# Masked attention of layer L2: GpSimd clears half of the exponentials, TensorE adds the mask to the other half of the scores

## Chip, cores and metric

One NeuronCore of a Trainium2 chip runs the whole program. The metric is the device time of one execution in microseconds (us); the kernel before has a median of 3147.22 us in 3 runs.

## What is computed

The program is a stack of eight stages on `x` of shape (4, 512, 256) with a context `ctx_1024` of shape (4, 1024, 256): four layers, each an attention and a feed-forward part. Only the attention of layer L2 is touched: 16 heads of 16 dimensions, 512 queries, 1024 keys, batch of 4, with a mask that is the same for all batches and heads.

```python
logits = jnp.einsum('bhqd,bhkd->bhqk', q, k) * SCALE
mask = attn_mask[None, None, :, :]            # mask_SxS2_bk0, (512, 1024)
masked = jnp.where(mask, logits, -1000000000.0)
weights = jax.nn.softmax(masked, axis=-1)
weights = weights * mask.astype(weights.dtype)
denom = jnp.maximum(weights.sum(axis=-1, keepdims=True), 1e-09)
weights = weights / denom
out = jnp.einsum('bhqk,bhkd->bhqd', weights, v)
...
x = x + out @ Wo.T                            # x enters through a layer norm
```

## The kernel before

`head_attention` is built twice: for L1 (biased, no mask; its tiles are named L1a_) and for L2 (masked; L2a_). Four heads form a group, `G = 4` groups form a batch, so there are `SLOTS = 16` slots, slot s being batch s // 4 and group s % 4. A slot has 16 steps w: step 4u + j takes the pair u of key tiles (key tile 2u + kk, 128 keys each, kk = 0 or 1) for head j of the group. The engines meet only in semaphores; the order on each engine is fixed by a table, `script`, of (step, priority, job), that TensorE (PE) and VectorE (DVE) both walk.

In each step PE makes the scores of 128 keys x 512 queries for kk = 0 and 1 (`scores_of`, L1227, each followed in L2 by a matmul of the identity with the mask tile `biask`, L1230, that adds -2^30 where a key is hidden). ScalarE (ACT) turns the pair into exponentials `ex` (L1295, 128 x 1024), of which there are `NE = 8` buffers. In every second step PE multiplies values with exponentials of four heads (`products`, L1242, four matmuls), accumulating in bank O; the values have a column of ones, so that O also holds the sums.

The exponent needs the maximum of the scores, which is found one slot ahead: two more score matmuls per step (L1174, "max" jobs), each in one of the three banks of the queue V, from which DVE takes the maximum with the mask added (L1366). When a slot's 32 maxima are there, `negate` on DVE makes their negatives in three bf16 parts with five tiny instructions (L1326 to L1330), PE turns them (the "neg" job, L1179) and they go to the rows of `qst` that enter the next slot's scores. V is first in, first out: PE can fill a bank only when DVE has emptied the one three jobs earlier.

The rest is done between these steps. k, q, xT and v jobs make the next batch's keys, queries and values; GpSimd (POOL) splits each k or q chunk into three bf16 parts (`split`, L984 to L990, four instructions on 128 x 1024), the queue of SyncE (SP) stores them to DRAM (`store`, L1009) and loads them stacked (`stack_keys` L1018, `stack_queries` L1028, six DMAs each). At a slot's end ACT copies O to `osb` (L1282), SP spreads the sums (`take_sums`, L1041), DVE inverts them ("invert", L1356), SP brings the inverses back over DRAM (L1046, L1051) and POOL multiplies them in (`divided`, L1141 to L1146). POOL also normalises the rows of a later batch (`rows`, L1132).

Of the kernel before, what the change touches and what calls it, by code (L numbers as in the profile page):

```python
# [868 lines left out]
def head_attention(K, name, scale, biased, masked):  # L869
# [15 lines left out]

    first, script, visits = [], [], {}
# [10 lines left out]
    for b in range(1, B):  # L897
        start = UNITS * G * (b - 1)
        script += [(start + 2 + 6 * m + h, 2, ("k", b, m, h)) for m in range(DT) for h in range(2)]
        script += [(start + 4 + f, 2, ("xT", b, f)) for f in range(DT)] + [(start + 11 + m, 2, ("q", b, m)) for m in range(DT)]  # L900
    for b in range(B):
# [4 lines left out]
        for q in range(QT):  # L906
            script.append((UNITS * G * (b + 1) + (13 + q if b < B - 1 else 7), 2, ("y", b, q)))
# [16 lines left out]
    with ExitStack() as c:  # L924
# [16 lines left out]
        if masked:  # L941
            mraw = ex[:, :, :].rearrange("p e n -> p (e n)")[:, 0:QT * SK // 4].bitcast(U8).rearrange("p (q n) -> p q n", q=QT)
            biasq = sb(c, pre + "biasq", [P, QT, SK], BF16); biask = sb(c, pre + "biask", [P, KT, S], BF16)
# [9 lines left out]
        inv_s, ones_in = sem(pre + "inverse_ready"), sem(pre + "ones_in")  # L953
# [12 lines left out]
        def buffers(chunk):  # L966
            return whole[USES[chunk]]
# [10 lines left out]
        def split(eng, chunk, chain):  # L978
# [4 lines left out]
            hi, mid, lo = three[:, 0, :], three[:, 1, :], three[:, 2, :]  # L983
            chain.mark(eng.tensor_copy(hi, f))  # L984
            chain.wait()
            chain.mark(eng.tensor_tensor(f, f, hi, ALU.subtract))
            chain.wait()
            chain.mark(eng.tensor_copy(mid, f))
            chain.wait()
            eng.tensor_tensor(lo, f, mid, ALU.subtract).then_inc(parts_of(chunk)[0], 1)  # L990
            eng.wait_ge(*parts_of(chunk))

# [4 lines left out]
        with nc.Block() as block:  # L997
            @block.sync
            def _(sp):
# [80 lines left out]
                for s in range(SLOTS - 1):  # L1080
# [22 lines left out]
            def _(pool):  # L1103
# [24 lines left out]
                def rows(b):  # L1128
                    V.wait_full(pool, 0, at["xT", b - 1, DT - 1])
                    for k in range(QT):  # L1130
# [16 lines left out]

                rows(1)
                for s in range(SLOTS + 1):
# [13 lines left out]
            def _(pe):  # L1163
# [52 lines left out]
                def scores_of(w):  # L1216
# [8 lines left out]
                    for kk in range(2):  # L1225
                        kt = 2 * u + kk
                        mm = pe.matmul(scores[w % 2][:, kk, :], kst[0:ROWS + 3, h, kt * P:(kt + 1) * P],  # L1227
                                       qst[0:ROWS + 3, h, :], start=True, stop=not masked)
                        if masked:
                            mm = pe.matmul(scores[w % 2][:, kk, :], identb[:], biask[:, kt, :], start=False, stop=True)  # L1230
                    mm.then_inc(s_full, 1)

                def products(s, u, kk):
                    g = s % G
                    if u == 0 and kk == 0 and s:
                        pe.wait_ge(o_free, s)
                    if u % 2 == 0 and kk == 0:
# [2292 lines left out]
```

## Time and profile before

| | |
|---|---|
| runs | 3146.82, 3147.22 and 3158.6 us, median 3147.22 |
| profiled execution | 3142.89 us, of which the span is 3141.1 us |
| PE busy | 2796.9 us, 89% of the span |
| DVE, ACT, POOL busy | 1526.3, 1142.2 and 853.5 us |
| L2 attention, steps of its 16 slots | from 1422.5 us (first exponential) to 2006.6 us (last copy of O) |
| L1 attention, the same without a mask | 498.2 us to 966.7 us |

Times in rows are us from the start of the span, durations in groups are ns. A busy PE is one whose pipelined matmuls overlap, so its work is read from the distance of starts.

### The profile page before, as it was taken

The numbers are of one execution on the slowest core, as the hardware profiler recorded it, in microseconds if no ns is written. First come the engines' busy times: TensorE is split into PE (matmuls) and PEld (weight loads), VectorE is DVE, ScalarE is ACT, GpSimd is POOL, SyncE is SP. The second block draws the span as 40 slices with busy tenths as digits, with TensorE's granted clock in tenths as the row PEclk, the third lists the DMA queues.
The fourth block names the chain that finished last, engine by engine and source line by source line (L and its number), as shares of the span: only waits on it lengthen the run. The fifth ranks groups of instructions, "written<-read, shape, count | busy, mean of one in ns | idle before, by whom it ended". The sixth has DMA issues, their size and how long they took to land. (4 is left out here: it accounts for less than half of the span.)

```text
span 3141.1 us, 42969 instructions
## 1 busy us (share of the span) xinstructions
PE 2796.9 (89%) x14983; PEld 1674.4 (53%) x15036; DVE 1526.3 (49%) x3810; ACT 1142.2 (36%) x2197; POOL 853.5 (27%) x732
## 2 busy tenths in 40 slices
PE   8999868999996899968999999729899999969998
PEld 5555422333333799923333333317655656659997
DVE  4222467877883111177777777271265555440111
ACT  1122322645654233203444444422155444423332
POOL 2000013123101333322121200013257465533332
PEclk9999987999997899969999999859899999979998
DMA  3000024432312899743232230152300000029997
GB/s 119 0 1 1 8 60 80 61 71 54 66 22 62 289 320 322 245 110 76 38 65 45 55 50 5 56 219 37 98 7 4 4 1 1 1 98 338 321 319 213
DMA packets 226227, 309.44 MB, mean 99 GB/s; under 512 B 33060, under 2 KB 176444, under 8 KB 226012
## 3 DMA queue, kind: packets, MB, share of 16 engines
q1 hardware_dynamic: 205516, 273.12, 30.6%
q0 software_dynamic: 20496, 33.57, 4.6%
q8 instruction: 121, 1.98, 0.3%
q14 instruction: 94, 0.77, 0.1%
HBM read 259.10 MB, written 46.66 MB: 97 GB/s over the span
## 5 line engine op out<-in xcount | busy, mean ns | idle before, releaser
L1366 DVE CUSTOM_DVE_ANT_0 PS<-PS,L2a_biasq 128x512 f32<-128x512 f32 x512 | 346.2, 711 | 124.3 <-PE PS L1174 124.0
L1295 ACT ACTIVATE L2a_ex<-PS 128x1024 f32<-128x1024 f32 x256 | 261.4, 1025 | 315.0 <-PE PS L1230 309.5
L1369 DVE TENSOR_REDUCE L1a_mx<-PS 128x1 f32<-128x512 f32 x512 | 326.2, 683 | 55.3 <-PE PS L1174 52.2
L1295 ACT ACTIVATE L1a_ex<-PS 128x1024 f32<-128x1024 f32 x256 | 254.5, 1023 | 235.6 <-PE PS L1227 234.7
L3177 POOL TENSOR_SCALAR L3a_sm<-L3a_sm,L3a_rs 128x128 f32<-128x128 f32 (+3 forms) x256 | 273.9, 1093 | 190.0 <-DVE L3a_rs L3420 185.2
L1227 PE MATMUL PS<-L2a_qst,L2a_kst 99*128 99x512 bf16 x512 | 199.1, 389 | 7.2 <-DMA L2a_qst<-L2a_nT 3.7
L1174 PE MATMUL PS<-L1a_kst,L1a_qst 96*128 96x512 bf16 x512 | 185.7, 399 | 13.7 <-DMA L1a_qst<-L1a_q_parts 12.4
L1174 PE MATMUL PS<-L2a_kst,L2a_qst 96*128 96x512 bf16 x512 | 184.9, 402 | 7.7 <-DVE L2a_mx L1366 5.4
L1230 PE MATMUL PS<-L2a_biask,identb 128*128 128x512 bf16 x459 | 176.7, 385 | 0.0
L1901 ACT ACTIVATE L1f_hT<-PS,L1f_b 128x128 f32<-128x128 f32 x312 | 89.3, 368 | 220.5 <-PE PS L1859 220.5
L1901 ACT ACTIVATE L3f_hT<-PS,L3f_b 128x128 f32<-128x128 f32 x312 | 89.3, 368 | 189.4 <-PE PS L1859 189.3
L1227 PE MATMUL PS<-L1a_qst,L1a_kst 99*128 99x512 bf16 x512 | 153.3, 382 | 4.2 <-DMA L1a_qst<-L1a_nT 4.0
L1859 PEld LDWEIGHTS PS<-L3f_xgT,L3f_w 128*128 128x128 f32 x1248 | 148.2, 195 | 3.4 <-DMA L3f_w<-in_L_ffn_expert_w_dram 1.5
L1859 PEld LDWEIGHTS PS<-L1f_xgT,L1f_w 128*128 128x128 f32 x1248 | 147.7, 195 | 3.5 <-DMA L1f_w<-in_L_ffn_w_dram 1.5
L1859 PE MATMUL PS<-L3f_xgT,L3f_w 128*128 128x128 f32 x1248 | 148.6, 278 | 1.1 <-DMA L3f_w<-in_L_ffn_expert_w_dram 1.1
L1859 PE MATMUL PS<-L1f_xgT,L1f_w 128*128 128x128 f32 x1248 | 148.2, 278 | 1.1 <-DMA L1f_w<-in_L_ffn_w_dram 1.1
L1174 PEld LDWEIGHTS PS<-L1a_kst,L1a_qst 96*128 96x128 bf16 x512 | 49.5, 97 | 177.3 <-DVE L1a_mx L1369 109.7
L3328 ACT ACTIVATE L3a_sm<-L3a_sm,L3a_nmx 128x128 f32<-128x128 f32 (+3 forms) x256 | 141.3, 557 | 5.3 <-DVE L3a_nmx L3414 5.2
L1242 PE MATMUL PS<-L1a_ex,L1a_v 128*32 128x512 f32 x1024 | 136.2, 604 | 7.8 <-ACT L1a_osb L1282 7.2
L1917 DVE TENSOR_SCALAR L1f_yo<-PS,L1f_slot_gate 128x256 f32<-128x256 f32 x39 | 18.9, 484 | 251.8 <-PE PS L1869 251.8
L1917 DVE TENSOR_SCALAR L3f_yo<-PS,L3f_slot_gate 128x256 f32<-128x256 f32 x39 | 18.9, 484 | 251.8 <-PE PS L1869 244.2
L1869 PE MATMUL PS<-L3f_w,L3f_hT 128*128 128x256 f32 x624 | 141.0, 379 | 0.0
(579 smaller groups left out, 4956.5 us busy)
## 6 DMA issues: line engine op xcount, KB each, us to landing
L1f_w<-in_L_ffn_w_dram SPq DMA_DIRECT2D x78, 1024.0 KB, 8.1
L3f_w<-in_L_ffn_expert_w_dram SPq DMA_DIRECT2D x78, 1024.0 KB, 8.0
L1a_kst<-L1a_k_parts SPq DMA_DIRECT2D x96, 128.0 KB, 4.5
L2a_kst<-L2a_k_parts SPq DMA_DIRECT2D x96, 128.0 KB, 4.2
L2f_w<-in_L_ffn_fc1s_dram SPq DMA_DIRECT2D x8, 1024.0 KB
L2f_w<-in_L_ffn_fc2s_dram SPq DMA_DIRECT2D x8, 1024.0 KB
L1a_k_parts<-L1a_parts SPq DMA_DIRECT2D x8, 768.0 KB, 3.5
L1a_qst<-L1a_q_parts SPq DMA_DIRECT2D x96, 64.0 KB, 5.2
```

What stands on the lines that cost most here:

```text
L1174: mm = pe.matmul(o, qst[0:ROWS, h, q * P:(q + 1) * P], kst[0:ROWS, h, half * 512:(half + 1) * 512], start=True, stop=True)
L1227: mm = pe.matmul(scores[w % 2][:, kk, :], kst[0:ROWS + 3, h, kt * P:(kt + 1) * P], qst[0:ROWS + 3, h, :], start=True, stop=not masked)
L1230: mm = pe.matmul(scores[w % 2][:, kk, :], identb[:], biask[:, kt, :], start=False, stop=True)
L1242: mm = pe.matmul(O[32 * j:32 * j + CW, :], v[:, g, kt, j, :], ex[:, (4 * u + j) % NE, kk * 512:(kk + 1) * 512], start=(kt == 0), stop=(kt ...
L1295: act.activation(ex[:, n % NE, :], scores[w % 2], ACT.Exp, scale=scale).then_inc(s_exp, 1)
L1366: ins = dve.tensor_tensor_reduce(o, o, biasq[:, q, half * 512:(half + 1) * 512], 1.0, -3e38, ALU.add, ALU.max, mx[:, q, h, half:half + 1])
L1369: ins = dve.reduce_max(mx[:, q, h, half:half + 1], o, AX.X)
L1859: mm = pe.matmul(PS[:, H_BANK[j % 2][m // 4], (m % 4) * P:(m % 4 + 1) * P], w1[:, j % SETS, k, m * P:(m + 1) * P], xgT[:, j % 2, k * P:(k ...
L1869: mm = pe.matmul(PS[:, Y_BANK[j % 2], 0:D], hT[:, j % 2, k, :], w2[:, j % SETS, k, :], start=(k == 0), stop=(k == FT - 1))
L1901: ins = act.activation(hT[:, j % 2, m, :], PS[:, H_BANK[j % 2][m // 4], (m % 4) * P:(m % 4 + 1) * P], M["act_fn"], bias=b1f[:, ds(e * FT + ...
L3177: pool.tensor_scalar(p, p, rs[:, i % 3, u, q:q + 1], None, ALU.mult).then_inc(pn_s, 1)
L3328: act.activation(p, p, ACT.Exp, bias=nmx[:, i % 3, u, q:q + 1], scale=SCALE, accum_out=su[:, i % 3, u, q:q + 1]).then_inc(exp_s, 1)
```

## The change

In L2 alone the even key tiles (kk = 0) get no mask matmul any more: `biask` keeps only the odd tiles. Instead POOL multiplies the exponentials of the even tiles, seen as int32, with a tile `keeps` of ones and zeros: one instruction for two heads, 128 x 2 x 512, eight per slot and 128 in all. PE multiplies the odd tile of a pair first and waits for POOL's semaphore before the even one. POOL's splits are cut into two pieces and put, as the divisions and the rows, between these instructions. The k, xT and q jobs of a batch begin one slot earlier for batches 2 and 3, the second k chunk and q come later in their slots, and y jobs three steps later. ACT's copy of O moves one exponential ahead. DVE bounds the sums by 1e-9 from below before it inverts them. SP's queue is written anew.

```diff
+    def first_group(b):
+        return G * (b - 1) - (1 if masked and b > 1 else 0)
+    def has_chunk(s, n):
+        return [b for b in range(1, B) if first_group(b) == s - n]
...
-        start = UNITS * G * (b - 1)
-        script += [(start + 2 + 6 * m + h, 2, ("k", b, m, h)) for m in range(DT) for h in range(2)]
-        script += [(start + 4 + f, 2, ("xT", b, f)) for f in range(DT)] + [(start + 11 + m, 2, ("q", b, m)) for m in range(DT)]
+        start = UNITS * first_group(b)
+        script += [(start + 2 + (11 if masked else 6) * m + h, 2, ("k", b, m, h)) for m in range(DT) for h in range(2)]
+        script += [(start + 4 + f, 2, ("xT", b, f)) for f in range(DT)]
+        script += [(start + (24 if masked else 11) + m, 2, ("q", b, m)) for m in range(DT)]
...
-                visits[UNITS * s + 4 * u + 5 + 2 * kk] = (s, u, kk)
+                visits[UNITS * s + 4 * u + 5 + 2 * kk] = (s, u, 1 - kk if masked else kk)
...
+                for s in range(SLOTS - 1 if masked else 0):
+                    g = s % G
+                    for b in has_chunk(s, 2):
+                        store(3 * b + 2)
+                    if s == 2:
+                        stack_keys(G)
+                        stack_queries(G)
+                    if g != 1 and s and s + G - 1 < SLOTS:
+                        stack_keys(s + G - 1)
+                        stack_queries(s + G - 1)
+                    if s:
+                        take_sums(s - 1)
+                        bring_inverses(s - 1)
+                    for n in range(2):
+                        for b in has_chunk(s, n):
+                            store(3 * b + n)
+                    if g == 1 and s > 1 and s + G - 1 < SLOTS:
+                        stack_keys(s + G - 1)
+                        stack_queries(s + G - 1)
+                    negated(s + 1)
...
+                def keep(s, u, p):
+                    pool.wait_ge(s_exp, UNITS * s + 4 * u + 2 * p + 2)
+                    n = 4 * u % NE + 2 * p
+                    e = ex[:, n:n + 2, 0:512].bitcast(I32)
+                    pool.tensor_tensor(e, e, keeps[:, u, None, :].broadcast_to([P, 2, S]), ALU.mult).then_inc(kept_s, 1)
...
+                for s in range(SLOTS if masked else 0):
+                    for u in range(4):
+                        keep(s, u, 0)
+                        keep(s, u, 1)
+                        for b in has_chunk(s, 0):
+                            if u == 0:
+                                split_high(pool, 3 * b, chain)
+                            if u == 1:
+                                split_low(pool, 3 * b, chain)
+                            if u == 3:
+                                split_high(pool, 3 * b + 1, chain)
+                        for b in has_chunk(s, 1):
+                            if u == 0:
+                                split_low(pool, 3 * b + 1, chain)
+                            if u == 1:
+                                split_high(pool, 3 * b + 2, chain)
+                            if u == 3:
+                                split_low(pool, 3 * b + 2, chain)
+                        if u == 2 and s:
+                            divided(s - 1)
+                        if s % G == 2 and s // G + 2 < B and u in (1, 3):
+                            rows(s // G + 2, range(u - 1, u + 1))
...
                         mm = pe.matmul(scores[w % 2][:, kk, :], kst[0:ROWS + 3, h, kt * P:(kt + 1) * P],
-                                       qst[0:ROWS + 3, h, :], start=True, stop=not masked)
-                        if masked:
-                            mm = pe.matmul(scores[w % 2][:, kk, :], identb[:], biask[:, kt, :], start=False, stop=True)
+                                       qst[0:ROWS + 3, h, :], start=True, stop=not masked or kk == 0)
+                        if masked and kk:
+                            mm = pe.matmul(scores[w % 2][:, kk, :], identb[:], biask[:, u, :], start=False, stop=True)
...
+                    if masked and kk == 0:
+                        pe.wait_ge(kept_s, 8 * s + 2 * u + 2)
...
-                    if s and n == 4:
+                    if s and n == (3 if masked else 4):
                         take(s - 1)
...
-                                dve.tensor_copy(biask[:, kt, :], PS[:, 4 + kt % 4, :].bitcast(BF16)[:, 0:S]).then_inc(mk_s, 1)
+                                turned = PS[:, 4 + kt % 4, :].bitcast(BF16)[:, 0:S]
+                                if kt % 2:
+                                    dve.tensor_copy(biask[:, kt // 2, :], turned).then_inc(mk_s, 1)
+                                else:
+                                    dve.tensor_scalar(keeps[:, kt // 2, :], turned, -1.0, None, ALU.is_ge).then_inc(mk_s, 1)
...
+                        if masked:
+                            do(dve.tensor_scalar(sums[:, s % 2, :], sums[:, s % 2, :], 1e-9, None, ALU.max))
                         dve.reciprocal(inv[:, s % 2, :], sums[:, s % 2, :]).then_inc(inv_s, 1)
```

On POOL, before, around the end of batch 0 and the start of batch 1 (L2a_kf and L2a_parts are a chunk and its bf16 parts, L2a_osb the copied O, L2a_rb the inverses):

```order
L1143 TENSOR_TENSOR L2a_rb<-L2a_osb,L2a_rb 128x512
L1146 TENSOR_TENSOR L2a_aT<-L2a_aT,L2a_rb 128x512
L1132 TENSOR_SCALAR L2a_xn<-X,L2a_mv,L2a_rstd 128x256 x4
L1141 TENSOR_TENSOR L2a_aT<-L2a_osb,L2a_rb 128x512
L984 CAST L2a_parts<-L2a_kf 128x1024
L986 TENSOR_TENSOR L2a_kf<-L2a_kf,L2a_parts 128x1024
L988 CAST L2a_parts<-L2a_kf 128x1024
L990 TENSOR_TENSOR L2a_parts<-L2a_kf,L2a_parts 128x1024
```

On POOL, of the changed kernel, from u = 1 of slot 8, in which the last chunk is split, into slot 10 (L2a_keeps is the tile of ones and zeros):

```order
L1186 TENSOR_TENSOR L2a_ex<-L2a_ex,L2a_keeps 128x2x512 x2
L991 CAST L2a_parts<-L2a_kf 128x1024
L993 TENSOR_TENSOR L2a_kf<-L2a_kf,L2a_parts 128x1024
L1186 TENSOR_TENSOR L2a_ex<-L2a_ex,L2a_keeps 128x2x512 x2
L1177 TENSOR_TENSOR L2a_rb<-L2a_osb,L2a_rb 128x512
L1180 TENSOR_TENSOR L2a_aT<-L2a_aT,L2a_rb 128x512
L1186 TENSOR_TENSOR L2a_ex<-L2a_ex,L2a_keeps 128x2x512 x2
L998 CAST L2a_parts<-L2a_kf 128x1024
L1000 TENSOR_TENSOR L2a_parts<-L2a_kf,L2a_parts 128x1024
L1186 TENSOR_TENSOR L2a_ex<-L2a_ex,L2a_keeps 128x2x512 x6
L1175 TENSOR_TENSOR L2a_aT<-L2a_osb,L2a_rb 128x512
L1186 TENSOR_TENSOR L2a_ex<-L2a_ex,L2a_keeps 128x2x512 x8
```

Two multiplications stand between any two other pieces of work, and a split is now two pieces.

On SP, before, from the store of the last chunk of batch 1 (slot 1) to the sums of slot 1 (taken in slot 2):

```order
L1009 DMA L2a_q_parts<-L2a_parts 128x6x512
L1041 DMA L2a_sums<-L2a_osb 32x1x16 x4
L1018 DMA L2a_kst<-L2a_k_parts 16x4x1024 x6
L1028 DMA L2a_qst<-L2a_q_parts 16x4x512 x6
L1046 DMA L2a_inverses<-L2a_inv 128x16
L1051 DMA L2a_rb<-L2a_inverses 16x512 x4
L1035 DMA L2a_qst<-L2a_nT 1x4x512 x3
L1018 DMA L2a_kst<-L2a_k_parts 16x4x1024 x6
L1028 DMA L2a_qst<-L2a_q_parts 16x4x512 x6
L1041 DMA L2a_sums<-L2a_osb 32x1x16 x4
```

On SP, of the changed kernel, slot 2 from its start:

```order
L1023 DMA L2a_q_parts<-L2a_parts 128x6x512
L1032 DMA L2a_kst<-L2a_k_parts 16x4x1024 x6
L1042 DMA L2a_qst<-L2a_q_parts 16x4x512 x6
L1032 DMA L2a_kst<-L2a_k_parts 16x4x1024 x6
L1042 DMA L2a_qst<-L2a_q_parts 16x4x512 x6
L1055 DMA L2a_sums<-L2a_osb 32x1x16 x4
```

In slot 2 the store and 24 loads now stand ahead of the sums of slot 1, where 12 loads stood.

## Rows read from the trace of the kernel before

**Rows 1.** Busy time of each engine in a stretch of about one batch
```profile
core 0: us, PE busy (x) PEld busy (x) DVE busy (x) ACT busy (x) POOL busy (x), PEclk, DMA share, GB/s
1566.00:1713.00 147.00, 141.07 (x740) 55.57 (x745) 107.22 (x296) 65.80 (x67) 31.45 (x22) 0.99 0.28 53
```

**Rows 2.** Costliest groups: busy us, mean ns of one | idle before, releaser
```profile
L1366 DVE CUSTOM_DVE_ANT_0 PS<-PS,L2a_biasq 128x512 f32<-128x512 f32 x512 | 346.2, 711 | 124.3 <-PE PS L1174 124.0
L1295 ACT ACTIVATE L2a_ex<-PS 128x1024 f32<-128x1024 f32 x256 | 261.4, 1025 | 315.0 <-PE PS L1230 309.5
...
L1230 PE MATMUL PS<-L2a_biask,identb 128*128 128x512 bf16 x459 | 176.7, 385 | 0.0
```

**Rows 3.** Two steps in order of time: start us, us, engine, line
```profile
1473.71 1.07 PE L1242 MATMUL PS<-L2a_ex,L2a_v 128*32 128x512 f32 x8
...
1477.43 1.07 PE L1242 MATMUL PS<-L2a_ex,L2a_v 128*32 128x512 f32 x8
...
1479.31 0.38 PE L1230 MATMUL PS<-L2a_biask,identb 128*128 128x512 bf16 x1
1479.53 0.59 PE L1174 MATMUL PS<-L2a_kst,L2a_qst 96*128 96x512 bf16 x2
```

**Rows 4.** POOL: a split in order of time, then two groups kept apart by shape
```profile
1433.53 1.04 POOL L984 CAST L2a_parts<-L2a_kf 128x1024 bf16<-128x1024 f32 x1 [35.78 <-DVE L2a_kf L1386]
1434.65 2.13 POOL L986 TENSOR_TENSOR L2a_kf<-L2a_kf,L2a_parts 128x1024 f32<-128x1024 f32 x1
1436.85 1.04 POOL L988 CAST L2a_parts<-L2a_kf 128x1024 bf16<-128x1024 f32 x1
...
L1121 POOL TENSOR_TENSOR X<-X,L1a_bo 128x1024 f32<-128x1024 f32 x4 | 9.4, 2348 | 23.2 <-PE PS L1174 23.0
...
L2043 POOL TENSOR_TENSOR L2f_ge<-L2f_xT 128x512 f32<-128x512 bf16 x4 | 7.1, 1776 | 38.3 <-DVE L2f_xT L2243 38.3
```

**Rows 5.** DVE's negation in slot 10, beside POOL, in order of time
```profile
1827.51 1.28 POOL L1143 TENSOR_TENSOR L2a_rb<-L2a_osb,L2a_rb 128x512 f32<-128x512 f32 x1 [25.55 <-DMA L2a_rb<-L2a_inverses]
1827.66 1.16 DVE L1327 TENSOR_TENSOR L2a_nsp<-L2a_nm 128x16 bf16<-128x16 f32 x1
...
1828.86 0.18 DVE L1328 TENSOR_TENSOR L2a_nr<-L2a_nm,L2a_nsp 128x16 f32<-128x16 f32 x1
1828.87 1.29 POOL L1146 TENSOR_TENSOR L2a_aT<-L2a_aT,L2a_rb 128x512 f32<-128x512 f32 x1
1829.07 1.12 DVE L1329 TENSOR_TENSOR L2a_nsp<-L2a_nr 128x16 bf16<-128x16 f32 x1
1830.23 0.18 DVE L1330 TENSOR_TENSOR L2a_nsp<-L2a_nr,L2a_nsp 128x16 bf16<-128x16 f32 x1
...
1831.20 0.39 PE L1179 MATMUL PS<-identb,L2a_nsp 128*12 128x128 bf16 x4 [2.12 <-DVE L2a_mx L1366]
```

**Rows 6.** PE at the neg job of slots 9 and 11, then its waits, 1420 to 2006
```profile
1796.95 0.39 PE L1179 MATMUL PS<-identb,L2a_nsp 128*12 128x128 bf16 x4 [0.18 <-DVE L2a_mx L1366]
...
1866.06 0.39 PE L1179 MATMUL PS<-identb,L2a_nsp 128*12 128x128 bf16 x4 [1.11 <-DVE L2a_mx L1366]
...
PE PS L1179 <- DVE L2a_mx L1366: 19.7, 14, 2.4
PE PS L1179 <- DVE L2a_nsp L1330: 3.0, 1, 3.0
```

**Rows 7.** A cast of DVE alone, and one while POOL works
```profile
1359.21 0.69 DVE L984 CAST L2a_parts<-L2a_kf 128x1024 bf16<-128x1024 f32 x1
...
1369.03 2.14 POOL L990 TENSOR_TENSOR L2a_ex<-L2a_ex 128x1024 bf16<-128x1024 f32 x1
...
1370.24 1.47 DVE L984 CAST L2a_parts<-L2a_kf 128x1024 bf16<-128x1024 f32 x1
```

**Rows 8.** The stretch behind the neg job of slot 12, granted clock third from last
```profile
1900.00:1905.00 5.00, 4.40 (x18) 1.75 (x23) 3.30 (x11) 1.31 (x2) 0.00 (x0) 0.66 0.01 4
```

**Rows 9.** SP's queue and POOL: loads, sums, a store and who waits for it
```profile
1538.07 2.66 SPq L1018 DMA_DIRECT2D L2a_kst<-L2a_k_parts  x6
1540.83 2.71 SPq L1028 DMA_DIRECT2D L2a_qst<-L2a_q_parts  x6
1549.40 2.48 SPq L1041 DMA_DIRECT2D L2a_sums<-L2a_osb  x4
...
1608.23 0.44 SPq L1009 DMA_DIRECT2D L2a_k_parts<-L2a_parts  x1
...
1611.93 1.04 POOL L984 CAST L2a_parts<-L2a_kf 128x1024 bf16<-128x1024 f32 x1 [4.91 <-DMA L2a_k_parts<-L2a_parts]
```

More of the change, by code:

```diff
@@ L1079, in _ @@
                     stack_queries(s)
-                for s in range(SLOTS - 1):
+                for s in range(SLOTS - 1 if masked else 0):
[18 more added lines that the diff above has]
+                    negated(s + 1)
+                for s in range(0 if masked else SLOTS - 1):
                     b, g = s // G, s % G
@@ L1126, in _, with rows @@
                 pool.wait_ge(rstd_s, 2)
-                def rows(b):
+                def rows(b, tiles=range(QT)):
                     V.wait_full(pool, 0, at["xT", b - 1, DT - 1])
-                    for k in range(QT):
+                    for k in tiles:
                         n = b * QT + k
@@ L1146, in divided @@
                     pool.tensor_tensor(aT[:, g // 2, :], aT[:, g // 2, :], rb[:, 1, :], ALU.add).then_inc(at_s, 1)
-                rows(1)
-                for s in range(SLOTS + 1):
+                def keep(s, u, p):
[3 more added lines that the diff above has]
+                    pool.tensor_tensor(e, e, keeps[:, u, None, :].broadcast_to([P, 2, S]), ALU.mult).then_inc(kept_s, 1)
+                rows(1)
+                if masked:
+                    pool.wait_ge(mk_s, 2 + KT)
+                for s in range(SLOTS if masked else 0):
[20 more added lines that the diff above has]
+                            rows(s // G + 2, range(u - 1, u + 1))
+                for s in range(SLOTS if masked else 0, SLOTS + 1):
+                    if masked:
+                        divided(s - 1)
+                        continue
                     b, g = s // G, s % G
@@ L1234, in products @@
                     g = s % G
-                    if u == 0 and kk == 0 and s:
+                    early = kk == (1 if masked else 0)
+                    if u == 0 and early and s:
                         pe.wait_ge(o_free, s)
-                    if u % 2 == 0 and kk == 0:
+                    if u % 2 == 0 and early:
                         V.wait_done(pe, 0, at["v", s // G, g // 2, u // 2])
                     pe.wait_ge(s_exp, UNITS * s + 4 * u + 4)
+                    if masked and kk == 0:
+                        pe.wait_ge(kept_s, 8 * s + 2 * u + 2)
                     kt = 2 * u + kk
@@ L1242, in products @@
                         mm = pe.matmul(O[32 * j:32 * j + CW, :], v[:, g, kt, j, :], ex[:, (4 * u + j) % NE, kk * 512:(kk + 1) * 512],
-                                       start=(kt == 0), stop=(kt == KT - 1), skip_group_check=True)
-                    if kk:
+                                       start=(u == 0 and early), stop=(u == 3 and not early), skip_group_check=True)
+                    if not early:
                         mm.then_inc(pv_s, 1)
```

24 lines of the change are left out of this document (15 added, 9 removed).

## The prediction

> **What bounds the kernel now.** First the busy times by stretch: over a stretch of the L2 attention of about one batch PE is busy 141.07 of 147 us at a granted clock of 0.99, DVE 107.22, ACT 65.80 and POOL 31.45 [rows 1]. Then the groups: ACT waits for PE before its exponentials (309.5 us in all), DVE waits for PE before its maxima (124.0 us), and PE's mask matmuls wait for nobody [rows 2]. So PE is the bound in these 584 us (1422.5 to 2006.6), and work taken off it counts until something else ends last. Then the steps in order of time: two consecutive steps without a job of another kind take 1477.43 - 1473.71 = 3.72 us, and a mask matmul moves the next start by 1479.53 - 1479.31 = 0.22 us [rows 3]. Last, where PE does wait: nearly only at the neg job, 15 times, 19.7 + 3.0 = 22.7 us in sum [rows 6]. That is the place that decides this change, and the rows of the negation show why.
>
> **What the change removes.** 256 of the 512 mask matmuls (one per step, 16 steps, 16 slots) at 0.218 us each, the unrounded 0.22: **-55.8 us**. A pair of light steps falls from 3.72 to 3.28 us. DVE needs two maxima per step, and in the group a maximum takes 711 ns, so at most 1.42 us of a step of 1.64; ACT needs 1.025 [rows 2]. Neither becomes the bound by its work alone.
>
> **POOL's 128 multiplications.** No row has an int32 multiplication on POOL. The nearest by size and kind is the f32 subtraction of 1024 elements per partition: 2.13 us, 2.20 from its start to the next start; with a broadcast operand 2.35 us [rows 4]. The dearest per element is 1.776 us for 512, so 3.55 us for 1024 [rows 4]. I take 2.25 us, as the pattern here is two long rows, and keep 2.13 and 3.55 as bounds. Eight in a slot are 18 us; a batch has 4 x 18 = 72 us of them plus the 31.45 us of before, 103 us of at least 130. So POOL is not the bound, and is not until a multiplication costs (147 - 31.5) / 32 = 3.6 us.
>
> Does PE wait for one of them? In the step numbers of the program the last exponential of a pair of key tiles ends about one step after its scores, at step 4u + 4; the multiplication ends 2.25 us later; PE wants the even tile in step 4u + 7, three steps or some 5 us after. A piece of a split (a cast and a subtraction, 3.3 us with gaps [rows 4]) fits between. The tightest place is the slot in which q is split: POOL stands still there until the store before has landed (3.7 us from SP's issue to POOL's start [rows 9]), with multiplications queued behind it. Worked through with these durations it is some 1 to 2 us early. I cost the new wait at nothing, with 0 to 3 us for each of three such slots as its bound; its cover is the three steps between odd and even tile.
>
> **What POOL's work does to DVE.** This is the largest term against the change. In slot 10 DVE's second instruction of the negation, 16 elements per partition, takes 1.16 us and ends with POOL's L1143; L1328 passes in 0.18; L1329 takes 1.12 and ends with POOL's L1146; L1330 passes in 0.18 [rows 5]. So an instruction of DVE that reads two tiles of SBUF stands behind POOL's running one, up to twice per negation. PE then finds the V bank full and waits 2.12 us at the neg job; where POOL is idle it waits 0.18, with one collision 1.11 [rows 5, 6]. The wait is about the time held plus 0.15 us. POOL's instructions there were 1.28 us long; now they are 2.25 and there are far more. Slot by slot, with the negation starting about 2.2 us into step 10:
> - slots 0, 3, 7 (first half of a split before u = 2): two collisions, about 4.3 us each, 13;
> - slots 1, 4, 8 (q split): the same, 13;
> - slot 6 (rows): about 3.5; slot 14, where nothing follows: 4;
> - slots 2, 5, 9 to 13: the first multiplication of u = 2 ends about when the negation starts, and the second begins about when it ends. Either it slips through (0.3) or is caught once (2.3): 1.3 on average, 9 in sum.
> Sum 42 us against 22.7: **+19 us**, with 10 (all seven slip through) and 43 (two collisions of 2.25 everywhere, 4.4 each) as the bounds.
>
> The Trainium skill ("SBUF — State Buffer", section on who interferes with whom) says that a DVE instruction with two inputs in SBUF contends with a GpSimd instruction that reads SBUF. The rows agree on the 1.16 and 1.12 us. Read alone it would let all four two-input instructions be caught, 4 x 2.25 x 15 = 135 us less the 22.7; the rows show every second one passing in 0.18, and the sum above goes by them.
>
> **The clock.** In the 5 us behind the neg job of slot 12 the granted clock averages 0.66 [rows 8]: part of them at 1.2 instead of 2.4 GHz, right after PE had stood still for 2 us. (1 - 0.66) x 5 = 1.7 us lost. Of the 15 waits six had such a stretch behind them, all of them of about 2 us or more; none of the short ones as in [rows 6] had. With seven to eight more waits of over 2 us, some three more stretches: **+5 us** (0 to 15).
>
> **The bound on the sums.** DVE's new instruction before the inversion is one input, SBUF to SBUF. So is the cast that takes 0.69 us alone and 1.47 us beside POOL [rows 7]: it too stands behind POOL. Held up to 2.25 us at step 7 of each slot; DVE has some 0.3 us a step to make it up and V three banks: **+3 us** (0 to 8).
>
> **SP's queue in slot 2.** The store of q's parts waits for POOL's half split, about 5.5 us into the slot; its landing takes 3.7 us, then 6 + 12 loads are issued (2.71 + 2.66 + 2.71 us), and only then the sums [rows 9]: at about 17.6 us instead of 6.9 (the copy of O in step 4: three steps, an exponential and the copy). DVE meets the inversion in step 7 and stands there; the V banks carry PE some 2.6 us on. 10.7 - 2.6 = **+8 us** (0 to 12), once: in later batches these loads stand behind the sums.
>
> **Small ones.** Mask set-up: four of eight copies become conversions to int32 of 512 elements; a cast of 1024 takes 0.69 us [rows 7], so the four cost 2.8 us at most, and I take +1 over what they replace. The end: the last even products wait for a multiplication, +2; the copy of O one exponential earlier, -1. The k, xT, q and y jobs move within PE's order and none is added: 0, as PE remains their bound.
>
> **Sum**: -55.8 + 19 + 5 + 8 + 3 + 1 + 2 - 1 = -19 us. The profiled execution of 3142.9 us (span 3141.1) would become 3124; against the median of 3147.2 it is **3128 us**.
>
> **The rivals.**
> - *Nothing is caught* (0.22). Negations fall between POOL's instructions, or POOL yields. For it: in seven slots the gap is there to within 0.1 us. Against: rows 5. Waits and clock as before: -55.8 + 8 + 1 + 1 = -46, so 3101 us.
> - *Every negation is caught twice* (0.15), the case on the other side. DVE lags behind the held inversion, so that the negation of the seven quiet slots meets both multiplications: waits 66 - 22.7 = +43, nine more clock stretches of 1.7 us, +15, full V banks +6, SP +8, rest +2: +18, so 3165 us. It decides from a mean wait at the neg job of about 3.2 us: 15 x (3.2 - 1.5) + 15 = 40 = 55.8 - 16.
> - *The int32 multiplication is dear* (0.10). Up to 3.55 us POOL takes 31.5 + 114 = 145 us a batch, the old time: about 3145 us. At 4.3, twice the f32 row, it takes 169 a batch for three batches and 147 instead of 122 for the last: +91, 3238 us. It decides from 3.6 us.
> - *The forecast* (0.45): 3115 to 3141 us. The remaining 0.08 is a stall at a place that I hold for covered, such as the even products.
>
> **How the numbers follow.** About 0.5% (15.7 us) is what a measurement of this kernel can tell from no change, so faster means below 3131.5. Of the forecast some 0.6 lies below it: 0.28 + 0.22 + 0.03 = 0.53 faster. Same: 0.17 + 0.07 (the lower part of the caught-twice case) + 0.04 + 0.02 = 0.30. Slower: 0.17. The range of 3098 to 3160 us leaves out the lower half of the first rival, the upper half of the second and the dear multiplication.
>
> **What the profile after would show.** Right: 256 mask matmuls left; the multiplication at 2.1 to 2.4 us; the value products (L1242) not waiting for POOL; L1327 and L1329 of DVE at 1 to 2.3 us in many slots and at 0.17 in some; the waits of the neg job at 35 to 50 us; one DVE wait of some 8 to 10 us for the sums in slot 2; more stretches at a lower clock. Wrong: products waiting for POOL in every pair (a dear multiplication or a backlog), negation waits still near 23 us (faster than forecast) or above 55 (no gain), or DVE's inversion held so long that PE waits at the maxima of steps 8 and 9 as well.

## The result, and the profile after

Four runs of the changed kernel have a median of 3110.26 us (3105.4 to 3113.09), four of the kernel before beside them 3147.02 us: a ratio of 0.9876 (95% interval 0.9848 to 0.9905). The change gains 37 us where 19 were forecast. The profiled execution, the slowest of the changed kernel's four, took 3113.09 us (span 3111.4), 30 us under its counterpart; the sums below are made against these two.

The view of two steps, now of the changed kernel (start us, us, engine, line), shows the light pair at 3.27 us where it was 3.72 [rows 3], so the mask matmuls give what was forecast:

```profile
1497.92 1.06 PE L1312 MATMUL PS<-L2a_ex,L2a_v 128*32 128x512 f32 x8
1501.19 1.07 PE L1312 MATMUL PS<-L2a_ex,L2a_v 128*32 128x512 f32 x8
```

The busy times of the same stretch as [rows 1]:

```profile
1566.00:1713.00 147.00, 134.71 (x692) 50.51 (x704) 119.14 (x310) 67.84 (x68) 106.73 (x55) 0.95 0.29 56
```

The costliest groups (busy us, mean ns of one | idle before, releaser), which answer to [rows 2]:

```profile
L1442 DVE CUSTOM_DVE_ANT_0 PS<-PS,L2a_biasq 128x512 f32<-128x512 f32 x512 | 344.3, 716 | 71.0 <-PE PS L1241 64.3 <-DVE L2a_rstd L1391 0.2
L1186 POOL TENSOR_TENSOR L2a_ex<-L2a_ex,L2a_keeps 128x1024 int32<-128x1024 int32 x128 | 300.3, 2353 | 165.8 <-ACT L2a_ex L1365 164.2
L1365 ACT ACTIVATE L2a_ex<-PS 128x1024 f32<-128x1024 f32 x256 | 260.8, 1023 | 276.9 <-PE PS L1297 214.3 <-DMA a_ctx<-in_ctx_dram 58.8
```

PE is still the bound: DVE and ACT wait for it. POOL works 106.73 us of 147 instead of 31.45. An int32 multiplication takes 2.353 us, the price of the f32 row with a broadcast operand [rows 4], not the 2.25 taken. The granted clock of the stretch fell from 0.99 to 0.95.

PE's waits of 1420 to 1980 us (total, times, longest us) answer to the last two lines of [rows 6]:

```profile
PE PS L1246 <- DVE L2a_mx L1442: 20.6, 13, 5.3
PE PS L1241 <- DVE L2a_mx L1442: 14.1, 3, 13.6
PE PS L1246 <- DVE L2a_nsp L1400: 5.1, 1, 5.1
PE PS L1312 <- POOL L2a_ex L1186: 2.5, 1, 2.5
```

The neg jobs wait 20.6 + 5.1 = 25.7 us, hardly more than the 22.7 of before, where the forecast had 42. By slot: 5.27 in slots 3 and 7, 4.39 in slot 6, 5.14 in slot 14, 1.18 in slot 8, and 0.6 us or less in every other one. The quiet slot 10, on POOL, DVE and PE in order of time, which answers to [rows 5]:

```profile
1814.92 2.35 POOL L1186 TENSOR_TENSOR L2a_ex<-L2a_ex,L2a_keeps 128x1024 int32<-128x1024 int32 x1 [0.92 <-ACT L2a_ex L1365]
...
1817.83 0.17 DVE L1397 TENSOR_TENSOR L2a_nsp<-L2a_nm 128x16 bf16<-128x16 f32 x1
...
1818.45 0.17 DVE L1400 TENSOR_TENSOR L2a_nsp<-L2a_nr,L2a_nsp 128x16 bf16<-128x16 f32 x1
...
1818.51 2.35 POOL L1186 TENSOR_TENSOR L2a_ex<-L2a_ex,L2a_keeps 128x1024 int32<-128x1024 int32 x1 [1.25 <-ACT L2a_ex L1365]
...
1819.43 0.39 PE L1246 MATMUL PS<-identb,L2a_nsp 128*12 128x128 bf16 x4 [0.52 <-DVE L2a_mx L1442]
```

POOL waits 1.25 us for the exponentials between two multiplications, and the whole negation (its reduction starts 0.2 us ahead of the first row of DVE shown) falls into that gap: it starts 0.3 us after the one multiplication ends and its last instruction runs as the other starts. Slot 3 is the opposite (POOL, DVE, PE):

```profile
1563.64 4.66 POOL L1186 TENSOR_TENSOR L2a_ex<-L2a_ex,L2a_keeps 128x1024 int32<-128x1024 int32 x2
1568.25 1.26 POOL L1175 TENSOR_TENSOR L2a_aT<-L2a_osb,L2a_rb 128x512 f32<-128x512 f32 x1
...
1563.99 0.19 DVE L1396 TENSOR_REDUCE L2a_nm<-L2a_mx 128x16 f32<-128x32 f32 x1
1564.21 1.82 DVE L1397 TENSOR_TENSOR L2a_nsp<-L2a_nm 128x16 bf16<-128x16 f32 x1
1566.06 2.26 DVE L1398 TENSOR_TENSOR L2a_nr<-L2a_nm,L2a_nsp 128x16 f32<-128x16 f32 x1
1568.36 1.18 DVE L1399 TENSOR_TENSOR L2a_nsp<-L2a_nr 128x16 bf16<-128x16 f32 x1
1569.58 0.18 DVE L1400 TENSOR_TENSOR L2a_nsp<-L2a_nr,L2a_nsp 128x16 bf16<-128x16 f32 x1
...
1570.56 0.59 PE L1246 MATMUL PS<-identb,L2a_nsp 128*12 128x128 bf16 x4 [5.27 <-DVE L2a_mx L1442]
```

POOL has a backlog there (a piece of a split stood ahead), its instructions follow each other without a gap, and three of DVE's are held in a row, each to the end of one of POOL's. The reduction is not held at all.

Slot 2: SP's queue, the bound on the sums and PE's wait.

```profile
1503.08 0.38 SPq L1023 DMA_DIRECT2D L2a_q_parts<-L2a_parts  x1
1503.57 3.70 SPq L1032 DMA_DIRECT2D L2a_kst<-L2a_k_parts  x6
1507.65 2.65 SPq L1042 DMA_DIRECT2D L2a_qst<-L2a_q_parts  x6
1510.40 3.44 SPq L1032 DMA_DIRECT2D L2a_kst<-L2a_k_parts  x6
1513.94 2.71 SPq L1042 DMA_DIRECT2D L2a_qst<-L2a_q_parts  x6
1516.69 2.48 SPq L1055 DMA_DIRECT2D L2a_sums<-L2a_osb  x4
...
1524.68 0.17 DVE L1431 TENSOR_SCALAR L2a_sums<-L2a_sums 128x16 f32<-128x16 f32 x1 [14.41 <-DMA L2a_sums<-L2a_osb]
...
1525.87 0.61 PE L1241 MATMUL PS<-L2a_kst,L2a_qst 96*128 96x512 bf16 x1 [13.59 <-DVE L2a_mx L1442]
```

The windows view of the 21 us behind it, granted clock third from last:

```profile
1524.00:1545.00 21.00, 19.02 (x96) 7.17 (x98) 16.35 (x50) 8.39 (x9) 11.71 (x7) 0.84 0.26 45
```

The stall that was forecast is there, 13.59 us on PE instead of 8: DVE stood 14.41 us at the sums, and the banks of V carried PE over only 0.8 us of it. Behind it the granted clock is 0.84. Over the stretch of 1430 to 1950 us, before and then after, it is 0.98 and 0.96:

```profile
1430.00:1950.00 520.00, 493.94 (x2588) 193.40 (x2635) 384.04 (x1061) 231.44 (x235) 90.94 (x63) 0.98 0.25 47
1430.00:1950.00 520.00, 475.10 (x2491) 176.10 (x2536) 412.48 (x1123) 247.74 (x250) 366.57 (x183) 0.96 0.25 47
```

### The profile page after: what moved, and what is told of

It is laid out like the page before. It is cut to its first block and busy times, and to the rows that moved or that the text cites. A ratio compares the mean times of both kernels' runs of the same rounds, so it can differ in the third digit from the quotient of the medians.

```text
span 3111.4 us, 42687 instructions
## 1 busy us (share of the span) xinstructions
PE 2747.0 (88%) x14733; PEld 1646.2 (53%) x14780; DVE 1538.8 (49%) x3826; ACT 1143.3 (37%) x2197; POOL 1151.5 (37%) x860
## 5 line engine op out<-in xcount | busy, mean ns | idle before, releaser
L1186 POOL TENSOR_TENSOR L2a_ex<-L2a_ex,L2a_keeps 128x1024 int32<-128x1024 int32 x128 | 300.3, 2353 | 165.8 <-ACT L2a_ex L1365 164.2
L1294 PE MATMUL PS<-L2a_qst,L2a_kst 99*128 99x512 bf16 x512 | 158.3, 391 | 4.3 <-DMA L2a_qst<-L2a_nT 4.2
L1294 PE MATMUL PS<-L1a_qst,L1a_kst 99*128 99x512 bf16 x512 | 153.3, 382 | 3.9 <-DMA L1a_qst<-L1a_nT 3.7
L1241 PEld LDWEIGHTS PS<-L2a_kst,L2a_qst 96*128 96x128 bf16 x512 | 50.7, 100 | 191.9 <-DVE L2a_mx L1442 116.3
L1993 DVE TENSOR_SCALAR L3f_yo<-PS,L3f_slot_gate 128x256 f32<-128x256 f32 x39 | 18.9, 484 | 253.8 <-PE PS L1945 247.6
L1241 PEld LDWEIGHTS PS<-L1a_kst,L1a_qst 96*128 96x128 bf16 x512 | 49.5, 97 | 177.5 <-DVE L1a_mx L1445 109.7
L1312 PE MATMUL PS<-L1a_ex,L1a_v 128*32 128x512 f32 x1024 | 136.2, 604 | 7.8 <-ACT L1a_osb L1352 7.2
L1312 PE MATMUL PS<-L2a_ex,L2a_v 128*32 128x512 f32 x1024 | 139.5, 617 | 3.0 <-POOL L2a_ex L1186 2.5
```

Of the source, the lines that this page charges most:

```text
L1186: pool.tensor_tensor(e, e, keeps[:, u, None, :].broadcast_to([P, 2, S]), ALU.mult).then_inc(kept_s, 1)
L1241: mm = pe.matmul(o, qst[0:ROWS, h, q * P:(q + 1) * P], kst[0:ROWS, h, half * 512:(half + 1) * 512], start=True, stop=True)
L1312: mm = pe.matmul(O[32 * j:32 * j + CW, :], v[:, g, kt, j, :], ex[:, (4 * u + j) % NE, kk * 512:(kk + 1) * 512], start=(u == 0 and early), ...
```

## The experiments

Twelve kernels ran, each timed in three rounds beside the kernel before, experiment 11 in five; the kernel before had medians of 3144 to 3148 us there. The stage is counted from the first exponential of L2 to the end of the last: 582.0 us before, 549.4 after.

**1. SyncE's list in slot 2.**

```diff
+                    if s == 2:
+                        take_sums(s - 1)
+                    for b in has_chunk(s, 2):
+                        store(3 * b + 2)
...
+                    if s == 2:
+                        bring_inverses(s - 1)
                     if g != 1 and s and s + G - 1 < SLOTS:
                         stack_keys(s + G - 1)
                         stack_queries(s + G - 1)
-                    if s:
+                    if s and s != 2:
                         take_sums(s - 1)
```

> One edit to the changed kernel: in slot 2 SP takes the sums of slot 1 before the store and the 24 loads, and brings the inverses back after the first 12 loads. Queue theory (SP's order alone makes DVE stand 14.4 us at the bound of the sums, PE 13.6 us at the maxima, and the half clock behind it): the 13.6 us wait goes to under 2 us, the stretch of half clock behind it (13.7 us, worth 7) to 3.4 us or nothing, so 15 to 20 us less than the changed kernel: about 3092 us, a ratio to before near 0.983. Rival (the data is late whatever the order, as the copy of O or the landing is late): PE's wait moves to the scores of slot 4 or stays, 0 to 5 us less, 3106 us.

3104.16 us (ratio 0.9872, 0.9849 to 0.9895); span 3103.4, stage 542.1. PE's view of slot 2:

```profile
1514.47 0.39 PE L1245 MATMUL PS<-L2a_kst,L2a_qst 96*128 96x512 bf16 x1 [1.20 <-DVE L2a_mx L1446]
...
1519.17 0.58 PE L1245 MATMUL PS<-L2a_kst,L2a_qst 96*128 96x512 bf16 x1 [3.44 <-DMA L2a_qst<-L2a_q_parts]
```

The stall of 13.59 us is gone, so the order of the queue was its cause; 1.20 + 3.44 us stand in its place, as the queries now come late. The profiled stage gains 7.3 us, less than half of what was expected, and in the whole time the gain does not show: the ratios, 0.9872 and the change's 0.9876, can't be told apart.

**2 and 3. GpSimd's pieces moved, alone and with experiment 1.**

```diff
-                            if u == 1:
+                            if u == 2:
                                 split_low(pool, 3 * b, chain)
...
-                        if u == 2 and s:
+                        if u == 3 and s:
                             divided(s - 1)
-                        if s % G == 2 and s // G + 2 < B and u in (1, 3):
+                        if s % G == 2 and s // G + 2 < B and u in (0, 3):
```

The rows of tiles 0 and 1 then stand at u = 0, the others at u = 3, and the k jobs of the second chunk come two steps later.

> One edit to the changed kernel: POOL's other work is moved away from u = 1 and u = 2's start: the second half of the first split from u = 1 to u = 2, the division from u = 2 to u = 3, the rows from u = 1, 3 to u = 0, 3, and the second k chunk's jobs two steps later. The work is the same. Collision theory (the negation is held by whatever POOL instructions run back to back behind piece and multiplication in slots 3, 6, 7 and 14): the neg waits of 5.3, 4.4 and 5.3 us fall to about 0.5, that of slot 14 from 5.1 to about 4, and the three stretches of 6.8 us at half clock go: 13 to 22 us less than the changed kernel, about 3092 us. Rival (POOL's load as such slows DVE, its place does not matter): neg waits stay within 2 us in sum, 3110 us.

> Both edits, SP's order in slot 2 and POOL's pieces. If the two causes are separate places of PE's time, their gains add: 28 to 40 us less than the changed kernel, 3070 to 3082 us, a ratio to before near 0.978. If one hides the other (slot 2 has a quiet negation only because of its stall), less than the sum: about 3090 us.

3121.01 us (0.9925, 0.9899 to 0.995) and 3118.04 us (0.9908, 0.9887 to 0.993): the medians of both lie above the change's, and their stages (557.8 and 552.3 us) are longer than 549.4. PE's waits in the first of them:

```profile
PE PS L1280 <- POOL L2a_aT L1180: 17.3, 3, 6.9
...
PE PS L1246 <- DVE L2a_mx L1442: 10.7, 13, 2.5
```

The held negations of slots 3, 6 and 7 went (neg jobs 10.7 + 3.9 = 14.6 us against 25.7), as the theory of the backlog says. But the y jobs at the start of a batch now wait for the division, 17.3 us that the change did not have. The stall of slot 2 is still in this run (12.6 us).

**4. The new order alone**: all mask matmuls stay on PE (with a mask tile for every key tile again), no multiplication, no wait for one.

```diff
-                        if masked and kk:
-                            mm = pe.matmul(scores[w % 2][:, kk, :], identb[:], biask[:, u, :], start=False, stop=True)
+                        if masked:
+                            mm = pe.matmul(scores[w % 2][:, kk, :], identb[:], biask[:, kt, :], start=False, stop=True)
...
-                        keep(s, u, 0)
-                        keep(s, u, 1)
...
-                    if masked and kk == 0:
-                        pe.wait_ge(kept_s, 8 * s + 2 * u + 2)
```

> The changed kernel with all mask matmuls on PE as before and without POOL's multiplications and PE's wait for them: it computes the whole, and what is left of the change is the order of SP, POOL and the jobs and the bound on the sums. My account: slot 2's stall of 8 to 13 us and its clock stay, neg waits stay near 23 us or fall a little as POOL is quieter: 3147 + 10 to + 22 us, 3157 to 3169 us. Rival (the new order itself is the gain, spreading the jobs over two slots): at or below 3147 us.

3150.4 us (1.0016, 1.0001 to 1.0031), stage 585.2, neg jobs 25.0 + 3.3 = 28.3 us. The new order gives nothing by itself; the expectation was too high, as slot 2 has no long stall while POOL is idle.

**5. The division kept where y needs it**, with both repairs:

```diff
-                        if u == 3 and s:
+                        if u == (3 if s % G else 2) and s:
                             divided(s - 1)
```

> Both lists of the run with both repairs (SyncE fetches the sums first in slot 2; GpSimd makes the low part of a first chunk after a later pair, the rows earlier), but in the first slot of a batch the division stays where the changed kernel has it, after the third pair of multiplications. Theory (what the moved pieces lost was the three waits of the y jobs for the division, 6.87, 6.87 and 3.57 us, and the half-clock stretches behind them, about 10 us): those go, the held negations of slots 3, 6 and 7 stay away, and the time is 3116 - 17 - 10 = about 3089 us (3086 to 3096), against 3110 for the change. Rival (moving GpSimd's pieces only moves the waits): the held negations or other waits of PE for GpSimd come back and it stays at 3104 to 3112, where the run with only SyncE's list stood.

3094.91 us (0.9843, 0.9827 to 0.986), stage 529.2, granted clock 0.98 from 1430 to 1950 us where the change has 0.96. PE's waits:

```profile
PE PS L1250 <- DVE L2a_mx L1446: 10.6, 13, 2.5
PE PS L1250 <- DVE L2a_nsp L1404: 4.1, 1, 4.1
PE PS L1245 <- DMA L2a_qst<-L2a_q_parts: 3.4, 1, 3.4
PE PS L1316 <- POOL L2a_ex L1190: 3.3, 2, 1.8
```

The waits of y are gone and nothing came in their place: the theory held, 23 us from the run with both repairs to this one for one condition.

**6. The low part of q earlier in slot 1** (`if u == (2 if s == 1 else 3)` ahead of `split_low(pool, 3 * b + 2, chain)`):

> The same, and in slot 1 alone GpSimd makes the low part of the query chunk one pair of multiplications earlier, with the division after the last pair, so that SyncE's store in slot 2 starts about 7 us earlier. Theory: the wait of a maximum in slot 2 for the stacked queries (3.44 us) goes, with half-clock time behind it: 4 to 7 us under the kernel beside it, 3083 to 3088 us. Rival: the division then comes later and the copy or a negation waits for it instead, no difference.

3089.09 us (0.9821, 0.9805 to 0.9838), the lowest median of the kernels that compute the whole function, though the ratios of experiments 5 and 9 to 11 can't be told from its own; its stage is 530.4 us and the queries are still waited for, 4.22 us. The theory of the earlier store failed: the store now stood behind the sums. The profiled executions do not show the 6 us between the medians of the last two (spans 3094.0 and 3091.9 us), so that difference stays open.

**7. No multiplications on GpSimd**: `keep` and PE's wait for it taken out, half of the mask matmuls stay. The even key tiles are then not masked at all, so this run shows a cost and is no version to use.

> The change without GpSimd's multiplications and without PE's wait for them: half of the mask matmuls stay, and the mask of the even key tiles is left out of the computation. Shows what the multiplications cost on GpSimd. The run with the new order alone took 3150 us with all mask matmuls; if a mask matmul costs its own time on PE and nothing more, this is 3150 - 55.8 = 3095 us (3088 to 3101), 15 us under the change: the stall in slot 2 (13.6 us), which the loaded GpSimd causes, goes, and so does the wait of 2.5 us at the end. Rival (GpSimd's multiplications hold nothing that PE waits for): 3107 to 3112 us as the change.

3078.44 us (0.9794, 0.9777 to 0.9812), stage 517.2, neg jobs 15.5 + 1.7 = 17.2 us, granted clock 0.99. From experiment 4 to this one the stage loses 68.0 us: 55.8 of the matmuls and 28.3 - 17.2 = 11.1 of waits at the neg jobs leave 1.1 us over. So a mask matmul is worth its own 0.218 us, and what POOL's multiplications cost the change is 549.4 - 517.2 = 32 us. That holds the stall of slot 2, which this run does not have: here POOL has q's parts ready earlier, and SyncE's store goes out at 1495.3 us instead of 1503.1.

**8. The multiplications beside all mask matmuls** (the `biask` edit of experiment 4 with `keep` left in; `keeps` has two tiles used in turn):

> The change with all eight mask matmuls kept beside the multiplications on GpSimd (these read a mask of two tiles over and over, so which keys they zero is not the reference's). The fourth corner of the square: if PE's saving and GpSimd's cost add up, it is 3110 + 55.8 = 3166 us (3160 to 3170), and its distance to the run with the new order alone (3150) is that of the change to the run without multiplications. Rival (slower pairs leave GpSimd room, so that the stall in slot 2 and the held negations shrink): 3150 to 3158 us.

3150.54 us (1.0019, 1.0009 to 1.0028), stage 581.2: the rival was right and the costs don't add. With heavy steps the multiplications are free (581.2 against 585.2 without them), with light ones they cost 32 us. PE's waits:

```profile
PE PS L1246 <- DVE L2a_mx L1443: 16.0, 13, 4.7
PE PS L1241 <- DVE L2a_mx L1443: 10.2, 2, 10.0
...
PE PS L1246 <- DVE L2a_nsp L1400: 1.3, 1, 1.3
```

17.3 us at the neg jobs and 10.2 at the maxima are 27.5 together, as much as the 28.3 us that experiment 4 spends at the neg jobs alone, with a quarter of POOL's work. How much POOL works does not tell what it costs; experiments 3 and 5, with the same work on POOL and stages of 552.3 and 529.2 us, show that the place of its pieces does.

**9. SyncE's store first again**, with the lists of experiment 6: in slot 2 store, keys and queries of slot 4, then sums and inverses.

> GpSimd's list as in the fastest kernel so far (3089 us), SyncE's list in slot 2 put as store(5), keys(4), queries(4), sums(1), inverses(1), keys and queries(5). There the store (ready when GpSimd's low part ended at 1500.5 us) stood behind the sums, which SyncE could not issue before the osb copy of 1507.0 us, and a maximum waited 4.22 us for the queries. Theory: store, keys and queries are issued in the free stretch before the osb copy, the queries land some 5 us earlier, the wait of 4.22 us and the half-clock stretch behind it (6.8 us, half of it lost) go: 3082 to 3085 us. Rival: the loads are drawn out and hold the sums (each group of loads 2.7 to 3.7 us), and the maxima behind the bound on the sums wait instead: 3087 to 3093 us.

3091.14 us (0.9817, 0.9797 to 0.9837), stage 528.7: no difference that can be told. The wait for the queries went, and the neg job of slot 2 waits 3.27 us.

**10 and 11. Copies instead of maxima in the negation**, with experiment 6 and with experiment 9.

```diff
-                    do(dve.tensor_tensor(nsp[:, :, 0, :], nm[:], nm[:], ALU.max))
+                    do(dve.tensor_copy(nsp[:, :, 0, :], nm[:]))
...
-                    do(dve.tensor_tensor(nsp[:, :, 1, :], nr[:], nr[:], ALU.max))
+                    do(dve.tensor_copy(nsp[:, :, 1, :], nr[:]))
```

> The fastest kernel so far (3089 us) with the first and third of the negation's four small instructions written as copies with one input, where they take the maximum of a tile with itself. Theory (a small VectorE instruction is held behind a running GpSimd instruction because it reads two inputs): the copies are never held, so of four holds possible two are left; in slots 4 and 8 and in the last slot it was the third instruction that was held (1.99, 2.0 and 2.25 us), so the waits of the neg jobs there (2.5, 2.5 and 4.1 us) shrink unless the next one is caught in its stead: 3083 to 3087 us. Rival (small VectorE instructions with tiles in SBUF are held whatever their inputs, as the bound on the sums with one input, 1.2 to 1.8 us, seems to be): 3087 to 3091 us with the same rows.

> Both edits together, the version meant to beat both kernels: if each gives what its theory says, 3089 - 6 - 4 = 3079 us (3076 to 3084); if neither does, 3087 to 3091 us.

3095.07 us (0.9831, 0.9811 to 0.9851) and 3092.79 us (0.9823, 0.9799 to 0.9847): nothing gained. Slot 4 of the first, POOL, DVE and PE:

```profile
1590.76 2.15 POOL L993 TENSOR_TENSOR L2a_kf<-L2a_kf,L2a_parts 128x1024 f32<-128x1024 f32 x1
...
1590.96 1.98 DVE L1403 CAST L2a_nsp<-L2a_nr 128x16 bf16<-128x16 f32 x1
...
1593.95 0.39 PE L1250 MATMUL PS<-identb,L2a_nsp 128*12 128x128 bf16 x4 [2.54 <-DVE L2a_mx L1446]
```

The copy, with one input, is held like the maximum was. In slot 2 of the second:

```profile
1507.85 6.96 POOL L1188 TENSOR_TENSOR L2a_ex<-L2a_ex,L2a_keeps 128x1024 int32<-128x1024 int32 x3
...
1508.49 6.35 DVE L1433 TENSOR_SCALAR L2a_sums<-L2a_sums 128x16 f32<-128x16 f32 x1
...
1515.85 0.61 PE L1243 MATMUL PS<-L2a_kst,L2a_qst 96*128 96x512 bf16 x1 [5.22 <-DVE L2a_mx L1444]
```

One instruction of 16 elements per partition stands 6.35 us, over what is left of three multiplications, and PE pays 5.22 us. The same two figures stand in slot 2 of experiment 10, where experiment 6 waits 4.22 us for the queries. In experiments 6 and 9 the same instruction starts as far (0.62 us) behind the first of a row of multiplications without a gap and ends with the first, after 1.76 us. Why it is held over three in the two runs with copies stays open.

**12. The change without the bound on the sums.**

```diff
-                        if masked:
-                            do(dve.tensor_scalar(sums[:, s % 2, :], sums[:, s % 2, :], 1e-9, None, ALU.max))
```

> The change without VectorE's lower bound on the sums (no sum is zero on these inputs, so the outputs stay). The prediction gave 3 us to this instruction. Theory after the result: its rows last up to 1.7 us, but no wait of PE follows them except in slot 2, so 3109 to 3112 us as the change, with the stall in slot 2 shorter by 0.2 to 1.7 us. The prediction's term: 3107 us or less.

3117.38 us (0.9903, 0.9882 to 0.9923), stage 552.5: neither theory. The neg jobs wait 31.4 + 1.5 = 32.9 us, 7.2 more than with the instruction, since slots 1, 4 and 8 are caught now (4.19, 4.20 and 4.18 us) and only slot 14 waits less (1.5). Slot 4 without the bound (POOL, DVE, PE):

```profile
1608.20 1.04 POOL L991 CAST L2a_parts<-L2a_kf 128x1024 bf16<-128x1024 f32 x1 [3.16 <-DMA L2a_k_parts<-L2a_parts]
...
1609.45 2.02 DVE L1398 TENSOR_TENSOR L2a_nr<-L2a_nm,L2a_nsp 128x16 f32<-128x16 f32 x1
1611.51 0.18 DVE L1399 TENSOR_TENSOR L2a_nsp<-L2a_nr 128x16 bf16<-128x16 f32 x1
1611.72 2.20 DVE L1400 TENSOR_TENSOR L2a_nsp<-L2a_nr,L2a_nsp 128x16 bf16<-128x16 f32 x1
...
1614.65 0.59 PE L1246 MATMUL PS<-identb,L2a_nsp 128*12 128x128 bf16 x4 [4.20 <-DVE L2a_mx L1440]
```

The same place of the change, with the bound (DVE, POOL):

```profile
1598.88 1.67 DVE L1431 TENSOR_SCALAR L2a_sums<-L2a_sums 128x16 f32<-128x16 f32 x1
...
1607.68 0.18 DVE L1400 TENSOR_TENSOR L2a_nsp<-L2a_nr,L2a_nsp 128x16 bf16<-128x16 f32 x1
...
1607.70 1.06 POOL L991 CAST L2a_parts<-L2a_kf 128x1024 bf16<-128x1024 f32 x1 [4.86 <-DMA L2a_k_parts<-L2a_parts]
```

POOL starts the split of q when SyncE's store of the chunk before has landed; SyncE sends that store behind the inverses, and these wait for DVE's bound, which is held 1.67 us. Without the bound POOL stands still 3.16 us instead of 4.86 and starts at 1608.20, 0.8 us ahead of the negation; with it, as the negation's last instruction runs. Counted from SyncE's store to the negation, the shift is the 1.7 us of the hold (4.5 us against 2.8).

## Why the prediction was off

The sign was right, and each kind of cost that the sum names is in the traces. The step that failed is the largest term against the change, the waits at the neg jobs: which negations would be caught, and how often. It was put at +19 us and measured +3. Term by term, in the order of the sum:

- **Mask matmuls, -55.8 us**: right (the light pair at 3.27 us; experiment 7 less experiment 4).
- **Waits at the neg jobs, +19 us**: this is the step that failed. Measured +3 (25.7 against 22.7), next to the "still near 23 us" that the prediction gave as a sign of being wrong. Of its slots, 0, 1, 4 and 8, for which two collisions of some 4.3 us each were forecast (17 us), waited 2.6 us in sum. In slot 4 POOL stood waiting for the store while the negation ran, and in slot 1 likewise. That stillness was among my rows for q's slots, as the tightest place for the products [rows 9], and the negation was not laid into it. The seven slots without a split waited 0.5 us at most where 1.3 on average stood: the gap does not average, since each of these slots runs like the last. Against this, slots 3, 6, 7 and 14 waited 20.1 us where 16 were forecast. There "every second one passes" did not hold: it was read from a place where POOL's instructions were 0.1 us apart, and where they follow without a gap three of DVE's are held in a row in slots 3, 6 and 7 and two in slot 14. Experiment 12 shows that slots 1, 4 and 8 do wait 4.2 us each, nearly the 4.3 forecast, where POOL's piece comes 1.7 us earlier against PE's steps. So the price of a collision was nearly right and its occurrence was guessed from a reckoning good to 1 or 2 us, where tenths decide. The lower bound of +10 was also mis-added: with 0.3 us in each of the seven slots its own sum gives +12 to +13, so even it did not reach down to +3.
- **Clock, +5 us**: near in size, by another way. Added up over stretches of ten us, the granted clock falls short of full by 10 us before and by 19 us after in the 16 slots; 4 us of the latter pass in slot 2 while PE stands, which leaves +4. The forecast had three more short stretches of half clock; there are fewer, five instead of six (slots 2, 3, 6, 7 and 14), but longer ones. That the two come out alike is luck.
- **SyncE's queue in slot 2, +8 us**: right in kind, 13.6 measured. The banks of V carried PE 0.8 us and not 2.6, and DVE stood 14.4 us at the sums and not the 10.7 reckoned; experiment 1 took the stall away.
- **Bound on the sums, +3 us**: held as forecast (up to 1.67 us), but no wait of PE in the changed kernel follows from it. Taking it away costs 7 us in the medians and 3 in the profiled stage, by the shift above. As a risk it was real: 6.35 us in slot 2 of experiments 10 and 11.
- **Small ones, +2 us**: the last even products wait 2.5 us. The mask set-up's +1 does not show: the first exponential starts at 1421.7 us instead of 1422.5.

Sum: -55.8 + 3 + 4 + 13.6 + 2.5 = -32.7, and the stage is 32.6 us shorter, the whole profiled execution 29.7. The median of all executions fell by 37. The multiplication's price, POOL's share and the cover of the even products were right, so the int32 multiplication was not dear; the rival "nothing is caught" was right for ten of the fifteen neg jobs (0.6 us or less) and wrong for slots 3, 6, 7 and 14.

In slot 3 of the change three VectorE instructions in a row are held. The Trainium skill says in "SBUF — State Buffer" (section "Who interferes with whom") that a VectorE instruction with two inputs in SBUF contends with one of GpSimd that reads SBUF; the trace agrees, and there all but the last of the four were held, which the prediction had ruled out by its rule that every second one passes. In experiment 10 a cast with one input was held for 1.98 us, and the bound on the sums, one input too, in experiment 11. The Trainium skill names, beside two inputs, VectorE's two-port mode ("GPSIMD Engine Reference", section "Key points"), and says that the engine takes such a mode by itself when a single source and the destination are in SBUF with outermost dimensions (of more than one element) that are both even or equal ("VectorE: DVE Perf Modes", section "What auto-detection actually checks"). The two rows agree with it: those dimensions are 4 and 16 here.

A version faster than both kernels exists: experiment 6, 3089.09 us, whose ratio of 0.9821 (0.9805 to 0.9838) lies clear of the change's 0.9876 (0.9848 to 0.9905). Of the 32 us that the multiplications cost the change it takes back 19 in the stage. Its remaining waits are 10.6 + 4.1 us at the neg jobs, 4.2 for the queries and 4.1 for multiplications. Whether the neg jobs could be freed of GpSimd's work altogether, with a negation on another engine, was not tried.

## What to carry to other kernels

When work moves from the engine that is the bound to GpSimd, ask first which small instructions of VectorE stand between two steps of the bound engine, and lay them into the gaps of GpSimd's list with the waits of that list included, a DMA's landing too; a repair by moving a piece costs nothing only if the next reader of the piece that is moved has been looked up (here y). Where the reckoning is coarser than the gap, the honest forecast is a choice between caught and not caught per place, and not a mean over them. An instruction that seems a mere cost can hold a chain in a lucky order: take it away alone and measure.

## What the runs showed of the hardware

- An int32 multiplication of 128 x 2 x 512 with a broadcast operand takes 2.353 us on GpSimd, as the f32 operation with a broadcast operand does (2.348).
- While GpSimd works, VectorE's two-input operations, a tensor-scalar and a cast between tiles in SBUF, of 16 elements per partition, can last to the end of GpSimd's instruction: 1.2 to 2.3 us instead of 0.17 to 0.18. The reduction ahead of them, beside a running multiplication in slot 3, took its usual 0.19.
- Without a gap on GpSimd's side this can repeat: on three successive VectorE instructions (slots 3, 6 and 7 of the change) or, in slot 2 of both runs with copies, on one over three multiplications (6.35 us). In slot 2 of experiments 6 and 9 the same instruction was held over one only (1.76 us), and the reciprocal behind it took its usual 0.25 beside the next multiplication.
- With mask matmuls on all tiles GpSimd's multiplications cost nothing (3150.5 against 3150.4 us), with half of them 32 us (3110.3 against 3078.4).
- In slots 6 and 7 of the change the granted clock was 0.50 (1.2 of 2.4 GHz) in the 5 us behind PE's waits of 4.39 and 5.27 us; behind the waits of 0.52 us it was 1.00.
